# Graph network layers: the parts of a message in three fp32 words instead of two

**Profiler page.** One profiled execution on the slowest core, in us unless ns is written; L12 is line 12 of the kernel. 1 busy time (PEld: TensorE's weight loads), 2 busy tenths in 40 slices (PEclk: granted clock), 3 DMA queues, 4 the chain that ended last, 5 costly groups with the idle time before them and its releaser, 6 DMA issues.

```text
span 1734.0 us, 26682 instructions
## 1 busy us (share of the span) xinstructions
PE 1101.5 (64%) x6454; PEld 825.9 (48%) x6454; DVE 1413.6 (82%) x3052; ACT 752.9 (43%) x1413; POOL 891.9 (51%) x824
## 2 busy tenths in 40 slices
PE   2788888836555556555555444555554766569987
PEld 2445555525444444444444333444443555447765
DVE  6889889738888889888897677777777887769998
ACT  5677777832222222222222333333333333258865
POOL 0000000027777777777777777777777777600000
PEclk9999999955555555555555555555555555579999
DMA  4000000035555555555555455554444556400000
GB/s 182 1 1 8 17 17 13 25 98 159 134 138 133 133 134 140 139 137 140 135 139 138 120 132 135 133 129 130 131 133 134 134 137 153 95 6 2 1 15 15
DMA packets 132223, 168.85 MB, mean 97 GB/s; under 512 B 61668, under 2 KB 102722, under 8 KB 131618
## 3 DMA queue, kind: packets, MB, share of 16 engines
q1 hardware_dynamic: 93250, 88.12, 18.5%
q0 software_dynamic: 38880, 79.68, 18.1%
HBM read 155.11 MB, written 12.58 MB: 97 GB/s over the span
## 4 chain that ended last, share of the span: by engine, by line
DVE 32%; POOL 23%; issue 17%; PE 11%; ACT 9%; DMA 5%; ACTq 2%; DVEq 1%; SPq 0%; POOLq 0%
POOL area L774 23%; DMA area<-kv_tab,dst_all 4%; ACT counts L817 4%; PE bank L1208 4%; DVE ya L2284 3%; DVE msg L2214 3%; DVE area L2221 2%; DVE sc L2225 2%; DVE agg L2204 2%; DVE msg L2209 2%; DVE agg L2214 2%; ACT area L825 2%; ACTq L461 2%; DVE msg L2204 2%; DVE area L1940 1%
## 5 line engine op out<-in xcount | busy, mean ns | idle before, releaser
L774 POOL DMA_INDIRECT area<-kv_tab,dst_all x810 | 888.3, 1097 | 617.9 <-issue 600.5
L1422 PEld LDWEIGHTS bank<-w_edge_t,ya 97*128 97x128 f32 x1620 | 359.0, 322 | 30.9 <-DMA ya<-ea_in 13.0
L1422 PE MATMUL bank<-w_edge_t,ya 97*128 97x96 f32 x1620 | 358.4, 406 | 12.4 <-DMA ya<-ea_in 12.4
L1439 PE MATMUL bank<-msg,oh_b 128*128 128x312 bf16 x405 | 119.5, 442 | 226.5 <-DVE msg L2214 226.5
L1439 PE MATMUL bank<-agg,oh_b 128*128 128x312 bf16 x405 | 117.4, 436 | 166.3 <-DVE agg L2214 166.3
L1940 DVE TENSOR_TENSOR area<-area,bank 128x480 f32<-128x480 f32 x162 | 105.7, 653 | 140.3 <-DMA area<-kv_tab,dst_all 72.5
L1056 ACT ACTIVATE agg<-sc 128x40 f32<-128x40 f32 x81 | 19.4, 239 | 396.1 <-DVE sc L2228 396.1
L1056 ACT ACTIVATE msg<-sc 128x40 f32<-128x40 f32 x81 | 19.4, 239 | 387.9 <-DVE sc L2228 387.9
L1439 PEld LDWEIGHTS bank<-msg,oh_b 128*128 128x128 bf16 x405 | 42.7, 121 | 272.6 <-DVE msg L2214 125.2
L1208 PE MATMUL bank<-area,agg 128*128 128x300 f16 x816 | 145.4, 308 | 31.2 <-ACT counts L817 20.1
L1633 DVE TENSOR_TENSOR area<-agg,key 128x1200 f16<-128x1200 f16 x204 | 149.9, 776 | 0.0
(11 more groups left out here) (241 smaller groups left out, 1919.2 us busy)
## 6 DMA issues: line engine op xcount, KB each, us to landing
ya<-ea_in SPq DMA_DIRECT2D x162, 240.0 KB, 3.1
agg<-slot_row SPq DMA_DIRECT2D x162, 157.5 KB
area<-kv_tab,dst_all POOLq DMA_INDIRECT x810
q_land<-q_tab SPq DMA_DIRECT2D x486, 7.9 KB
sum<-agg SPq DMA_DIRECT2D x3, 1261.0 KB, 12.2
kv_tab<-msg SPq DMA_DIRECT2D x25, 96.0 KB, 1.6
q_tab<-msg SPq DMA_DIRECT2D x25, 72.0 KB, 1.6
flush<-sum SPq DMA_DIRECT2D x27, 52.0 KB, 1.9
```

The costliest lines, as they stand in the source:

```text
L774: pool.indirect_dma_start(kv[:, n % KV_RING, j, :], None, kv_tab, bass.IndirectOffsetOnAxis(ap=dst_all[:, col:col + 1], axis=0)).then_inc( ...
L1422: last = nc.tensor.matmul(E_ps[u][:, j * D:(j + 1) * D], ea[0:D + 1, g % EA_RING, j * P:(j + 1) * P], w_edge_t[:, :], start=True, stop=True)
L1439: last = nc.tensor.matmul(acc[:, 0:3 * WT].rearrange("p (d k) -> p d k", k=3), oh_b[:, g % 2, j, :], halves_2[g % 2][:, j, :, 1:4], start= ...
```

**Old kernel.**

- device time, median of 3 runs: 1740.84 us (1737.63 to 1741.94)
- profiled execution: 1735.68 us, span 1734.0 us
- VectorE busy: 1413.6 us (82%)
- PE busy: 1101.5 us (64%)
- GpSimd busy: 891.9 us (51%)
- ScalarE busy: 752.9 us (43%)

**Computes.**

```python
Q_h = (x @ Wq + bq).reshape(N, H, D)
K_h = (x @ Wk + bk).reshape(N, H, D)
V_h = (x @ Wv + bv).reshape(N, H, D)
E = (edge_attr @ We + be).reshape(-1, H, D)
score = K_h[src_idx] * Q_h[dst_idx] / jnp.sqrt(jnp.asarray(D, x.dtype))
score = score * E
score = jnp.exp(jnp.clip(score.sum(-1, keepdims=True), -5.0, 5.0))
msg = V_h[src_idx] * score
wV = jax.ops.segment_sum(msg, dst_idx, num_segments=N)
Z = jax.ops.segment_sum(score, dst_idx, num_segments=N)
h_out = wV / (Z + 1e-06)
```

**Change tried.** Before, each value has two fp32 words: the whole value and the remainder `left`. The low part is written as bf16 into the lower half of the remainder's word, and PE reads three of the four halves. Now each value has three fp32 words side by side: whole, remainder and low part. The low part is written as a full fp32 word, and PE reads the upper half of each of the three. To make room, the first message buffer is laid over the tile `slot`, and `row_cast` over the second one.

```diff
-        slot = sb("slot", [P, NTP])
+        slot_msg = sb("slot_msg", [P, NTP + 2 * G * WT])
+        slot = slot_msg[:, 0:NTP]
...
-        msg = sb("msg", [P, 2, G, WT])
+        msg = slot_msg[:, NTP:].rearrange("p (u g d) -> p u g d", u=2, g=G)
...
-        row_cast = carve_agg(ROW_TURNS * P // 2).bitcast(bf16).rearrange("p (k n) -> p k n", k=ROW_TURNS)
-        msg_2 = [msg[:, :, :, :].rearrange("p u g d -> p (u g d)"), carve_agg(2 * G * WT)]
-        whole_2 = [m.rearrange("p (g d k) -> p g d k", g=G, k=2)[:, :, :, 0] for m in msg_2]
-        left_2 = [m.rearrange("p (g d k) -> p g d k", g=G, k=2)[:, :, :, 1] for m in msg_2]
-        halves_2 = [m.bitcast(bf16).rearrange("p (g d k) -> p g d k", g=G, k=4) for m in msg_2]
+        msg_2 = [slot_msg[:, 0:3 * G * WT], carve_agg(3 * G * WT)]
+        whole_2, left_2, low_2 = ([m.rearrange("p (g d k) -> p g d k", g=G, k=3)[:, :, :, k] for m in msg_2] for k in range(3))
+        upper_2 = [m.bitcast(bf16).rearrange("p (g d k h) -> p g d k h", g=G, k=3, h=2)[:, :, :, :, 1] for m in msg_2]
+        row_cast = (msg_2[1][:, 0:ROW_TURNS * P // 2].bitcast(bf16)
+                    .rearrange("p (k n) -> p k n", k=ROW_TURNS))
...
                         last = nc.tensor.matmul(acc[:, 0:3 * WT].rearrange("p (d k) -> p d k", k=3), oh_b[:, g % 2, j, :],
-                                                halves_2[g % 2][:, j, :, 1:4],
+                                                upper_2[g % 2][:, j, :, :],
...
-                    V.tensor_tensor(left_2[u], whole_2[u], halves_2[u][:, :, :, 1], ALU.subtract).then_inc(a.left, 1)
+                    V.tensor_tensor(left_2[u], whole_2[u], upper_2[u][:, :, :, 0], ALU.subtract).then_inc(a.left, 1)
...
-                    V.tensor_tensor(halves_2[u][:, :, :, 2], left_2[u], halves_2[u][:, :, :, 3], ALU.subtract
+                    V.tensor_tensor(low_2[u], left_2[u], upper_2[u][:, :, :, 1], ALU.subtract
                                     ).then_inc(a.parts, 1)
```

**After the run.** New time over old: 0.9708, so faster.

With the three words the kernel takes 1689.28 us (median of 8 runs, 1685.22 to 1695.33), against 1741.22 us (8 runs) before: a ratio of 0.9708, 95% interval 0.9688 to 0.9727, 52 us less. The profiled execution has a span of 1688.7 us, 45.3 us less than before. What follows accounts for these 45 us; the single runs before lay between 1737.6 and 1744.8 us, and the profiled one was quicker than all of them (1735.7 us).

What follows compares the result with a forecast made beforehand. The prediction took GpSimd's gathers to bound the edge loop, the kernel's longest stage. From 1740.8 us, 45 us less stretching and some 8 us given back made 37 us less, about 1704 us, range 1678 to 1728 in 8 of 10 cases.

Steps and rivals of the forecast that it cites:

- What bounds the loop: Edge loop: GpSimd's 810 gathers, 1.40 us apart, set the pace; time VectorE saves for itself would be worth nothing.
- The cause: Edge loop: gathers begun while the low part's subtraction runs are stretched, about 70 us; 45 us of it would go.
- What shortens the subtraction: Low part's subtraction: writing whole fp32 words instead of bf16 half words takes 0.70 us instead of 1.305.
- The step that failed: VectorE and PE accesses in the new layout: three-word strides should cost little; 98 us of VectorE time saved.
- The mis-sized terms: Gathers in the edge loop: 45 us of stretching goes at the subtraction, some 8 us returns at VectorE's other instructions.
- The way to the other side: Shifted gathers hit messages, one-hot, first subtraction in nearly every group: 55 us exceeds 45 saved, about 1751 us; slower 0.06.

**Why the prediction was right, and where it was off.**

**What bounds the loop: right for the kernel before.** The prediction said that GpSimd's gathers set the pace of the edge loop, and that VectorE's own time would be worth nothing. The change moved VectorE's busy time by 14 us (1413.6 to 1399.4) and the kernel by 52 us (1741.2 to 1689.3). With the subtraction replaced by a reduction equally long (1.30 us) that reads one SBUF tensor, VectorE was as busy as before and the kernel still took 1696.6 us. After the change it holds for the first half of the loop alone: between 1100 and 1200 us the gathers and the 0.30 us before each fill only 88 of 100 us.

**The cause: right.** The main cause of the measured outcome is that gathers are no longer held up by the subtraction that forms the low part. A gather that begins more than 0.04 us into one of a group's four instructions of VectorE with two SBUF inputs (messages, one-hot, and the subtractions that form remainder and low part) does not end until 0.5 to 0.8 us behind that instruction, where 0.95 us is its whole undisturbed time. The subtraction lasted 1.305 us, and 145 gathers were held up by it, 74 us together; with the change it is 40, by 7 us. In all, the time beyond the undisturbed 0.946 us fell from 124 to 46 us. That the inputs matter is shown: of 159 gathers that began inside the equally long reduction with one input, none was held up, and in the kernel before none of 128 that began inside products of fp32 tensors of which one input lies in PSUM.

The Trainium skill, "SBUF — State Buffer", section "Who interferes with whom", says that a VectorE instruction with two SBUF inputs contends with a GpSimd instruction that reads SBUF, and that a reduction never does on this chip. The traces agree: the gathers take their indices from a tile in SBUF, and 270 of the 318 that began inside the four such instructions of a group were held up, against 0 of 159 inside the reduction. The same section of the Trainium skill recalls a probe in which `tensor_tensor`, the operation of all four, did not stall a DMA; for the gathers here the measurement differs.

**What shortens the subtraction: right in kind, off in size.** It was the write of bf16 into every fourth half word that cost 1.305 us for 520 elements. A whole-word write on the old two-word stride, put over the remainder (that kernel leaves out the middle part), took 0.69 us and by itself brought the kernel to 1692.8 us; a half-word write on the new three-word stride took 1.88 us, and that kernel was slower than before, 1776.3 us.

**The step that failed: "Strides of three words instead of two should cost VectorE and PE little."** For VectorE they cost about 0.15 us in each of three instructions of a group (messages 0.66 to 0.80 us, remainder 0.70 to 0.85, low part 0.85 instead of the expected 0.70). Where the prediction counted on 98 us less, the three together became 27 us shorter, and VectorE's busy time fell by 14 us. PE's matmuls that add up the messages went from 436 and 442 to 451 and 454 ns (the two message buffers), which is little. The Trainium skill, "SBUF — State Buffer", section "Door 1: The DMA port swizzle (why `[64,N]` ≈ `[32,N]`)", says that accesses run at full rate only with at least two hits in a 16-byte line. The trace agrees in kind: 520 elements took 0.69 to 0.70 us on a two-word stride and a fifth more, 0.85 us, on a three-word stride.

**The mis-sized terms.** "Stretching" is the time of the gathers beyond 0.946 us each. The prediction took 45 us of it away at the subtraction, gave 8 back to other instructions that hold up gathers, put the gathers' waits for VectorE at nothing, and came to 37 us less (1704). Measured, 68 us went at the subtraction and 11 at the other instructions, and 30 us came back as pauses in the second half of the loop, in which GpSimd waits for VectorE to free a place in the ring (4 us before, 34 after). The sum between first and last gather was 49 us. That 1704 lies within 15 us of the 1689.3 measured is in part luck: the terms missed in opposite directions.

The whole-word write on two words did nearly what was forecast: at the subtraction the stretching fell from 74 to 28 us (forecast 70 to 25), at the other instructions it went from 48 to 50 (forecast 8 more). That the change took away still more, the failed step explains for the subtraction. A gather held up by the one-hot ends 0.82 us after it and the next begins 0.30 us later. Before, the subtraction started 1.10 us behind the one-hot, so this next gather fell just inside (33 of 47 times held up again). The slower remainder moves that start to 1.24 us, behind the gather's begin (0 of 44), and 7 us stay at the subtraction. Why the messages also hold gathers up for less (14 us, against 26 with two words) was not traced. With the whole-word write on two words, whose subtraction is shorter still but starts at 1.10 us, 80 us of stretching stayed in all. Adding three unused reductions of 0.21 us to that kernel, which move the start to 1.22 us, left 34 us, and the kernel fell from 1692.8 to 1677.4 us; one unused reduction of 0.52 us in another place left 85 us and 1699.4 us. In time, the three-word layout came out even with the whole-word write alone (1689.3 against 1692.8 us): what its stride frees at the gathers comes back as pauses.

**The way to the other side** was that shifted gathers fall on the other instructions in nearly every group. It did not come: messages, one-hot and remainder held gathers up by 48 us before and 37 us after.

What sets the pace in the second half, where GpSimd now pauses, was not tried. VectorE waits there between 900 and 1450 us for 39 us on PE and 37 us on ScalarE's part of the pair work, nearly as before; that this chain is the next bound is only argued. Over the whole span, in the chain of work that ended last, GpSimd's share fell from 23 to 13% and VectorE's rose from 32 to 39%.

**What to carry to other kernels.**

Where GpSimd's gathers set the pace, VectorE's instructions with two SBUF inputs are to be counted by whom they hold up, not by their own time: make them shorter, let them read one tensor from SBUF instead of two, or move them to where no gather begins. A write of 16-bit values into strided half words took twice as long here as one of whole words, and a stride of three words instead of two cost a fifth more. When a held-up transfer sets the start of the next, a delay of 0.1 us in the right place can keep that next one from being held up too.

**What the runs showed of the hardware that was not expected.**

- A half-word write of 520 elements took 1.305 us on a stride of two words and 1.88 us on three; whole words took 0.69 and 0.85 us.
- A gather held up by a whole-word subtraction or the one-hot ended 0.82 us behind it, by the messages 0.82 us with two words and 0.76 us with three; behind the half-word write it was 0.62 us with two words and 0.47 us with three.
- Over all seven kernels, 60 of the 61 gathers begun within the first 0.025 us of such an instruction escaped, and every one begun after 0.04 us ended 0.46 us or more behind it. In the kernel before, all 128 escaped that had begun inside a product with one input in PSUM.
- Three added reductions in each group whose result nothing uses, 101 us in all, made a kernel 15 us faster.
